# Hard attention in a graph network: the heads' picks turned one head at a time instead of packed into bits

**Trace summary.** One profiled execution on the slowest core, in us unless ns is written; L12 is line 12 of the kernel. 1 busy time (PEld: TensorE's weight loads), 2 busy tenths in 40 slices (PEclk: granted clock), 3 DMA queues, 4 the chain that ended last, 5 costly groups with the idle time before them and its releaser, 6 DMA issues.

```text
span 1165.6 us, 23245 instructions
## 1 busy us (share of the span) xinstructions
PE 885.2 (76%) x8752; PEld 601.1 (52%) x8752; DVE 878.4 (75%) x1627; ACT 729.8 (63%) x830; POOL 64.0 (5%) x122
## 2 busy tenths in 40 slices
PE   2645799999487987528899876616888888888985
PEld 2534466666334756414555443403656656656664
DVE  3968578888665566568797575518999999999992
ACT  3974667666450010616677676317898998898993
POOL 1000000000000020100111000000000100000000
PEclk9558799999798989777999897958999999999999
DMA  9900000000000000000000001991000000000000
GB/s 353 367 1 1 1 1 2 1 0 2 9 1 1 1 1 1 1 1 1 1 2 1 1 1 37 249 204 26 10 11 9 18 9 9 14 14 9 10 19 11
DMA packets 25505, 40.99 MB, mean 35 GB/s; under 512 B 2144, under 2 KB 22880, under 8 KB 23392
## 3 DMA queue, kind: packets, MB, share of 16 engines
q1 hardware_dynamic: 20848, 35.92, 9.8%
q10 hardware_dynamic: 4592, 4.20, 1.1%
HBM read 31.72 MB, written 8.39 MB: 34 GB/s over the span
## 4 chain that ended last, share of the span: by engine, by line
issue 34%; PE 19%; DVE 8%; ACT 4%; POOL 2%; DMA 1%; SPq 1%; POOLq 0%; DVEq 0%; ACTq 0%
PE psum L424 3%; PE psum L822 3%; PE psum L824 3%; DVE arena L1140 2%; PE psum L1026 1%; PE psum L1027 1%; PE psum L1028 1%; PE psum L803 1%; PE psum L810 1%; PE psum L1012 1%; DVE arena L1157 1%; DMA qk_rows<-arena 1%; PE psum L1016 1%; POOL arena L1474 1%; DVE arena L1153 1%
## 5 line engine op out<-in xcount | busy, mean ns | idle before, releaser
L1435 ACT ACTIVATE arena<-arena,row_min 128x2048 fp8e4<-128x2048 f32 x128 | 253.5, 1996 | 39.2 <-DVE row_min L1400 37.2
L1339 PE MATMUL psum<-arena 128*128 128x512 f16 x512 | 149.5, 398 | 77.6 <-DVE row_min L1400 45.9
L1400 DVE CUSTOM_DVE_ANT_0 arena<-psum,arena 128x1024 f32<-128x1024 f32 x128 | 156.1, 1221 | 13.3 <-PE psum L1339 11.6
L1400 DVE CUSTOM_DVE_ANT_0 arena<-psum,arena,row_min 128x1024 f32<-128x1024 f32 x128 | 163.8, 1281 | 1.4 <-PE psum L1339 0.3
L1352 PE MATMUL psum<-head_bit,arena 128*128 128x128 bf16 x2048 | 126.5, 220 | 3.5 <-issue 3.2
L1352 PEld LDWEIGHTS psum<-head_bit,arena 128*128 128x128 fp8e4 x2048 | 117.9, 98 | 20.1 <-issue 16.5
L1339 PEld LDWEIGHTS psum<-arena 128*128 (+1 forms) x512 | 38.5, 100 | 118.3 <-issue 62.7
L598 PE MATMUL psum<-arena 128*128 128x512 f16 (+1 forms) x384 | 95.4, 387 | 4.2 <-POOLq L140 4.2
L1362 PEld LDWEIGHTS psum<-arena 128*128 128x128 fp8e4 x2048 | 77.0, 99 | 41.1 <-issue 32.5
L424 PE MATMUL psum<-arena 128*128 128x256 f16 (+2 forms) x480 | 79.7, 324 | 13.0 <-ACT arena L1238 4.5
L1362 PE MATMUL psum<-arena 128*128 128x64 f16 x2048 | 83.6, 195 | 5.7 <-DVE arena L1409 4.7
(11 more groups left out here) (223 smaller groups left out, 1811.9 us busy)
## 6 DMA issues: line engine op xcount, KB each, us to landing
arena<-adj SPq DMA_DIRECT2D x16, 1024.0 KB, 8.0
qk_rows<-arena SPq DMA_DIRECT2D x16, 256.0 KB, 6.3
arena<-qk_rows SPq DMA_DIRECT2D x16, 256.0 KB, 5.1
arena<-x ACTq DMA_DIRECT2D x1, 2048.0 KB, 26.8
arena<-qk_rows SPq DMA_DIRECT2D x16, 128.0 KB, 4.5
x_save<-arena SPq DMA_DIRECT2D x1, 2048.0 KB, 11.6
arena<-qk_rows SPq DMA_DIRECT2D x4, 512.0 KB, 11.6
arena<-x_save SPq DMA_DIRECT2D x16, 128.0 KB, 2.0
```

The source lines that it names most:

```text
L1339: last = pe.matmul(psum[:, 2 * buf + c, :], q4[:, h, bass.ds(n * P, P)], k4[:, h, HB * q + CH * c:HB * q + CH * c + CH], start=True, stop= ...
L1400: dve.tensor_tensor_reduce(ms[h % 4][:, q], psum[:, 2 * buf:2 * buf + 2, :].rearrange("p a b -> p (a b)"), m3[par][:, HB * q:HB * q + HB], ...
L1435: act.activation(picks[par][:, h].rearrange("p (a b) -> p a b", a=2), ms[h % 4], ACT.Sign, bias=row_min[:, 1, h:h + 1], scale=-1.0, satura ...
```

**Starting point.**

| | before |
|---|---|
| median of 3 runs | 1167.99 us |
| profiled execution, its own time | 1167.4 us |
| its span | 1165.6 us |
| TensorE matmul, busy | 885.2 us (76%) |
| VectorE, busy | 878.4 us (75%) |
| ScalarE, busy | 729.8 us (63%) |
| GpSimd, busy | 64.0 us (5%) |
| score matmuls L1339, x512 (two for each scan) | 149.5 us |
| pack matmuls L1352, x2048 | 126.5 us |
| values matmuls L1362, x2048 | 83.6 us |
| unpack L1409, x128 | 54.1 us |
| byte copies L1441, x64 | 37.8 us |
| masks L1448, x16 | 31.9 us |

**Reference program.**

```python
Q, K, V = ((x @ W.T).reshape(n, 8, 32).transpose(1, 0, 2) for W in (WQ, WK, WV))
attn = jnp.einsum('hqd,hkd->hqk', Q, K) * SCALING + (Q @ we.T + be)
attn = jax.nn.softmax(attn + jnp.where(adj > 0, 0.0, -jnp.inf), axis=-1)
hard = (attn == jnp.max(attn, axis=-1, keepdims=True)).astype(jnp.float32) / HEADS
out = jnp.einsum('hqk,hkd->hqd', hard, V)
```

**Modification.** The bit packing goes. Picks become 0 or 1 (one as an 8-bit float): ScalarE writes those of six heads by an Exp of scaled differences, GpSimd those of heads 2 and 6 by a comparison. TensorE turns a head's picks with eight transposes of 128x128 16-bit elements, each holding two neighbouring 8-bit picks, into PSUM bank 6; ScalarE copies the 1024 16-bit elements back into one of four buffers, and the values matmul reads every second byte of it. The mask moves from ScalarE to GpSimd. The value rows are laid out by even and odd keys to match. Drains of the values follow one step behind instead of two.

```diff
+        turned = [at(o, [N // 2], U16) for o in (A_F + 16384, A_F + 18432, A_W)] + [turned_last[:]]
+        NO_EDGE, SCORE_UP, FAR = 2.0 ** 42, 2.0 ** 84, 2.0 ** 125
+        ONE_F8 = 56.0
+        ON_POOL = (2, 6)
+        PE_TURN = tuple(2 * h + 8 for h in range(H))
+        PE_VALUES = tuple(2 * h + 11 for h in range(H))
+        ACT_TAKE = 3
...
         def l3_tensor(pe):
-                def pack(g):
...
+                def turn(d, h):
+                    if h in ON_POOL:
+                        need(pe, gp_ok, n * NP - NP * d + ON_POOL.index(h) + 1)
+                    else:
+                        need(pe, pick_ok, n * NA - NA * d + ON_ACT.index(h) + 1)
+                    need(pe, kept_ok, n * H - H * d + h)
+                    bank = psum[:, 6, :].bitcast(F16)
+                    for b in range(N // 2 // P):
+                        last = pe.transpose(bank[:, P * b:P * b + P],
+                                            picks[(par + d) % 2][:, h, 2 * P * b:2 * P * b + 2 * P].bitcast(F16), ident16[:])
+                    last.then_inc(turn_ok, 1)
 
                 def values(d, h):
-                    need(pe, up_ok, n * 8 - 8 * d + h + 1)
+                    need(pe, kept_ok, n * H - H * d + h + 1)
...
+                    picked = turned[h % 4].bitcast(F8)
                     for j in range(T):
-                        last = pe.matmul(psum[:, 7, 64 * h:64 * h + 64], hb[h % 2].bitcast(F8)[:, P * j:P * j + P],
+                        c = 2 * P * (j // 2) + j % 2
+                        last = pe.matmul(psum[:, 7, 64 * h:64 * h + 64], picked[:, c:c + 2 * P - 1:2],
                                          G[:, j, :, DH * h:DH * h + DH], start=(j == 0), stop=(j == T - 1))
...
                 for s in range(16):
                     if has(n, 0):
                         scores(s)
+                    for d in (1, 0):
+                        for h in range(H):
+                            if PE_TURN[h] == s + 16 * d and has(n, d):
+                                turn(d, h)
+                            if PE_VALUES[h] == s + 16 * d and has(n, d):
+                                values(d, h)
...
         def l3_vector(dve):
-                def unpack(d, h):
...
         def l3_scalar(act):
+                def pick(h):
                     need(act, tt_ok, n * 16 + SECOND[h] + 1)
...
+                    act.activation(picks[par][:, h].rearrange("p (a b) -> p a b", a=2), ms[h % 4], ACT.Exp,
+                                   bias=row_min[:, 1, h:h + 1], scale=-1.0, saturate=False).then_inc(pick_ok, 1)
+
+                def keep(d, h):
+                    need(act, turn_ok, n * H - H * d + h + 1)
+                    need(act, av_ok, n * H - H * d + h - 3)
+                    act.activation(turned[h % 4], psum[:, 6, :].bitcast(U16), ACT.Copy).then_inc(kept_ok, 1)
...
                 for h in range(H):
+                    if has(n, 0) and h in ON_ACT:
+                        pick(h)
+                    if h < 3 and has(n, 1):
+                        keep(1, H - 3 + h)
+                    if h >= 3 and has(n, 0):
+                        keep(0, h - 3)
+                    if h == ACT_TAKE and has(n, 1):
+                        take(1)
...
         def l3_pool(pool):
+            for n in range(T):
+                if n >= 1 and n + 1 < T:
+                    mask(n + 1)
+                for h in ON_POOL:
+                    pick(n, h)
+                if n:
+                    add_up(n - 1)
```

More of the change, by code:

```diff
@@ L111, in adjacency_net @@
         ones16 = sb("ones16", [P, P], F16)
-        head_bit = sb("head_bit", [P, H, P], BF16)
+        turned_last = sb("turned_last", [P, N // 2], U16)
         wsc = sb("wsc", [P, 6, 9], F32)
@@ L191, in load_pool @@
             nc.gpsimd.tensor_scalar(off_diag[:], ident32[:], -1.0, 1.0, ALU.mult, ALU.add).then_inc(consts_ok, 1)
-            for h in range(H):
-                nc.gpsimd.tensor_scalar(head_bit[:, h], ident32[:], 2.0 ** h, 0.0, ALU.mult, ALU.add
-                                        ).then_inc(consts_ok, 1)
             pool.wait_ge(wmax_ok, 1)
@@ L301, in load_vector @@
                 row_stats(dve, fronts[0], t)
-            dve.wait_ge(consts_ok, 6 + H)
+            dve.wait_ge(consts_ok, 6)
         def set_diagonal_aside(dve):
@@ L1229, in l3_linear @@
                 last = product(pe, psum[:, 4 + t // 2, D * (t % 2):D * (t % 2) + D],
-                               lambda hl, k: hT[g % 2][:, hl, k, P * t:P * t + P], lambda hl, k: wsv[:, hl, k])
+                               lambda hl, k: hT[g % 2][:, hl, k, 2 * P * (t // 2) + t % 2:2 * P * (t // 2) + 2 * P:2],
+                               lambda hl, k: wsv[:, hl, k])
             return last
@@ L1294, in adjacency_net @@
         m3 = [at(A_F + 8192 * b, [N], F32) for b in range(2)]
-        hb = [at(A_F + 16384 + 2048 * b, [N], U8) for b in range(2)]
-        bits = at(A_W, [N], U8)
+        turned = [at(o, [N // 2], U16) for o in (A_F + 16384, A_F + 18432, A_W)] + [turned_last[:]]
         o_hl = at(A_W + 2048, [2, D], F32)
@@ L1303, in adjacency_net @@
         picks = [at(A_SG + 16384 * b, [H, N], F8) for b in range(2)]
[L1304 to L1307, removed]
+        picks_u8 = [at(A_SG + 16384 * b, [H, N], U8) for b in range(2)]
+        sc_ok, tt_ok, pick_ok, gp_ok, turn_ok, kept_ok, av_ok, oa_ok, od_ok, m3_ok = (
+            sem("l3_" + n) for n in ("scores", "row_min", "picks_act", "picks_pool", "turned", "turned_kept", "values",
+                                     "out_hi", "out", "mask"))
         xt_ld, st_ok = [sem("l3_x0"), sem("l3_x1")], [sem("l3_stored0"), sem("l3_stored1")]
         gate_v, gate_t = sem("dve_gate"), sem("pe_gate")
-        gate_p3 = sem("l3_pool_gate")
         row_min = sb("row_min", [P, 2, H], F32)
         PS_OFF = (0, 1)
+        NO_EDGE, SCORE_UP, FAR = 2.0 ** 42, 2.0 ** 84, 2.0 ** 125
+        ONE_F8 = 56.0
+        ON_POOL = (2, 6)
+        ON_ACT = tuple(h for h in range(H) if h not in ON_POOL)
+        NA, NP = len(ON_ACT), len(ON_POOL)
+        PE_TURN = tuple(2 * h + 8 for h in range(H))
+        PE_VALUES = tuple(2 * h + 11 for h in range(H))
+        ACT_TAKE = 3
         def steps(eng, step):
@@ L1323, in steps @@
             step(T, T // 2, 0)
-            step(T + 1, T // 2, 1)
         def l3_tensor(pe):
@@ L1341, in scores @@
                     last.then_inc(sc_ok, 1)
-                def pack(g):
-                    need(pe, sg_ok, n * 8)
-                    need(pe, pe_ok, n * 4 - 4 + g)
-                    pe.sem_inc(gate_t, 1)
[L1348 to L1354, removed]
+                def turn(d, h):
[4 more added lines that the diff above has]
+                    need(pe, kept_ok, n * H - H * d + h)
+                    pe.sem_inc(gate_t, 1)
+                    bank = psum[:, 6, :].bitcast(F16)
[3 more added lines that the diff above has]
+                    last.then_inc(turn_ok, 1)
                 def values(d, h):
-                    need(pe, up_ok, n * 8 - 8 * d + h + 1)
+                    need(pe, kept_ok, n * H - H * d + h + 1)
                     if h == 0:
@@ L1368, in step @@
                         scores(s)
[L1369 to L1377, removed]
+                    for d in (1, 0):
[4 more added lines that the diff above has]
+                                values(d, h)
             pe.wait_ge(lay_ld, 16 * 8 * C)
             steps(pe, step)
-        PE_PACK, PE_VALUES = (4, 7, 9, 11), (14, 15, 16, 17, 18, 19, 20, 21)
-        DVE_UNPACK, ACT_TAKE, ACT_MASK = (11, 12, 13, 14, 15, 16, 17, 18), 1, 5
         def l3_vector(dve):
@@ L1392, in scan @@
                     if q == 0:
-                        need(dve, sg_ok, n * 8 + h - 3)
+                        o, d = (h - 4, 0) if h >= 4 else (h + 4, 1)
+                        if o in ON_POOL:
+                            need(dve, gp_ok, n * NP - NP * d + ON_POOL.index(o) + 1)
+                        else:
+                            need(dve, pick_ok, n * NA - NA * d + ON_ACT.index(o) + 1)
                     else:
@@ L1401, in scan @@
                                              psum[:, 2 * buf:2 * buf + 2, :].rearrange("p a b -> p (a b)"),
-                                             m3[par][:, HB * q:HB * q + HB], 1.0, -0.5 * NEG if q == 0 else row_min[:, 0, h:h + 1],
+                                             m3[par][:, HB * q:HB * q + HB], SCORE_UP,
+                                             FAR if q == 0 else row_min[:, 0, h:h + 1],
                                              ALU.add, ALU.min, row_min[:, q, h:h + 1]).then_inc(tt_ok, 1)
-                def unpack(d, h):
[L1406 to L1414, removed]
-                        scan(s)
[L1416 to L1421, removed]
+                if has(n, 0):
+                    for s in range(16):
+                        scan(s)
+            dve.tensor_scalar(sc[:, 6:7], kG[:, WV:WV + 1], 1.0 / 8, None, ALU.mult).then_inc(l3c, 1)
```

(43 more changed lines are left out.)

**Effect.** Slower: a run takes 6.0% more time than it did.

| | before | after |
|---|---|---|
| median | 1167.32 us (10 runs, 1161.22 to 1173.09) | 1236.0 us (10 runs, 1234.13 to 1239.52) |
| ratio to before, 95% interval | | 1.0599 (1.0574 to 1.0623) |
| span of the profiled execution | 1165.6 us | 1232.3 us |
| TensorE matmul, busy | 885.2 us | 826.8 us |
| VectorE, busy | 878.4 us | 839.8 us |

What follows compares the result with a forecast made beforehand. The last stage was taken to be bound by a loop through the one bank of turns, its step 3.5 us longer: 1168 + 53 over 15 steps - 11 at the end = 1210 us, range 1172 to 1245.

Steps and rivals of the forecast that it cites:

- a loop through one PSUM bank: Last stage: pick, copy, turn, scores, two scans and handoffs take 6.9 us from a scan's end to the fourth after, not 4.7.
- three rounds of 6.9 and one of 5.7: Last stage's step: rounds of 6.9 us, one in four relieved to 5.7, come to 26 us, 53 us more over 15 steps.
- The end: From the last scan to the kernel's end: 25 us before, some 14 after, so 11 us come back.
- One relief: Last stage: heads on GpSimd relieve one loop in four, from 6.9 us to 5.7 or so.
- that GpSimd's mask and picks would fit in the slack: Last stage: GpSimd's mask and picks should fit in the slack; no size was given.
- The opposite way: Last stage: overlooked slack lets ScalarE run at 20.7 us a step; 16 steps give 29 us, end 11: 1128 us; faster 0.12.

**Why the prediction was right, and where its sizes were off.**

- **Main cause: a loop through one PSUM bank and three engines that work in order.** The forecast was that the step would go from 22.5 to 26 us, though TensorE and VectorE have less work and ScalarE no more, because the copy of a turned head stands on ScalarE behind a pick that waits for a late scan, the next turn waits for that copy to free the bank, and the scores of a coming scan stand behind that turn. The trace shows one round of it at 6.94 us per four scans (forecast 6.9), where four scans alone take 4.7. Shown by two edits that add and remove nothing: with the copies moved ahead of the picks on ScalarE the kernel took 1188.4 us, with the turns moved two scans later on TensorE 1188.6, both for 1236.0. So the loop is worth 47 us over the limit next in line.
- **The time, 1210 us forecast for 1236.0, missed mainly on the step: 26.0 us against 27.35.** Three parts. The forecast's own terms, three rounds of 6.9 and one of 5.7, make 26.4 and were put down as 26; with GpSimd's picks cut to a quarter the step at the full clock was 26.52, so the loop's size was right. GpSimd's picks add 0.6 (27.12 less 26.52, both at the full clock), and the slower clock in some steps 0.2 (27.35 less 27.12). Over 15 steps that is 20 us. The last tile's own scans, which the forecast left out, were drawn out as well: from the first scan's start to the last one's they take 27.07 us (from 1187.31) for 20.41 (from 1118.47), 6.7 more. The end gave 2.2 us less than forecast, and the stage's first scan started 3.2 us earlier.
- **One relief came out in size, not for the reason given.** The forecast was that heads on GpSimd relieve one loop in four, to 5.7 us. In the changed kernel a step at the full clock is rounds of 7.53, 6.93, 6.93 and 5.73 us, so one in four is that short. But these rounds run through the picks of heads 7, 1, 3 and 5, which are all ScalarE's; GpSimd's only lengthen the first, which is 7.03 us with short picks on GpSimd. What shortens the last is the order of the scans: the second half of head 7 is the last scan of a step and comes one scan earlier than the pattern of the others. That the sum of the step fits so well is in this part luck.
- **The step that failed outright: that GpSimd's mask and picks would fit in the slack.** The mask does, with 1.97 us. The pick takes 7.16 us where the scans that need its buffer leave 4.7. No row of the kernel before had GpSimd on 2048 elements; the nearest were 128 elements in 0.30 us and a two-operand addition of 256 in 0.73 us, and the second, scaled by size, would have said 5.8. With the loop as it is this costs little: VectorE waits 1.6 us at most for it, and a pick over a quarter of the keys, of 2.00 us, left the time at 1236.0, as VectorE then waited that much longer for scores (75.1 us for 60.3 in 260 us) and the clock was low in more of the steps. With the copies moved ahead it is the limit, 2.7 us twice a step, and it is why the kernel then stays 1.7% above the one before: with short picks as well it took 1139 to 1154 us. The chain of waits gave GpSimd's pick 6% of the span, more than any other line, and making it short was worth nothing: on a loop the chain shows one of several ways round. The Trainium skill says in the GPSIMD Engine Reference, section "4.1 Engine selection", that one-input elementwise work on GpSimd is roughly line-rate. The mask agrees (2048 elements in 1.97 us), the pick doesn't (7.16 us), and the measurement decides.
- **The end: 11 us forecast, 8.8 found.** After the last scan the changed kernel needs 16.6 us for the 25.4 of before; the forecast had 14. Part of it is that the last transposes take 1.01 us for eight and the values 1.06, where at the full clock of the steps before they took 0.61 and 0.64.
- **The opposite way, 1128 us with ScalarE as the limit at 20.7 us a step,** didn't come by the change. With the copies ahead of the picks and GpSimd's picks over a quarter of the keys, which leaves work out, the step was 21.06 us and the kernel took 1139 to 1154 us, some 2% under the one before. So ScalarE's work fits in a step shorter than that of before, and the order and GpSimd's picks hide it; whether the whole work can be done in that time is not shown, as no run made GpSimd's full pick faster or put it elsewhere.

**What to carry to other kernels.**

Fewer busy microseconds on the busiest engines say nothing where engines work in order and share one buffer: follow one item round (who frees the buffer, what stands ahead of that instruction in its queue, and what that waits for), add the durations, and compare with the time that the bounding engine takes for the same stretch. If the round is longer, move one instruction in one queue, so that what frees the buffer no longer stands behind something that waits for newer work; it cost nothing here and was worth 47 us. Before work goes to GpSimd, look for a row of the same size and types, not only of the same instruction.

**What the runs showed of the hardware that was not expected.**

GpSimd's tensor_scalar took 1.97 us for 2048 bytes to 32-bit floats with a constant and a per-row addend, and 7.16 us for 2048 32-bit floats to bytes with a per-row operand, whether it compared or subtracted; 512 elements of the latter took 2.00 us.

TensorE's clock didn't answer alike to the same pause. Two of the changed kernel's turns, one step apart, each after 3.14 us without work:

```profile
986.63 0.61 PE L1355 MATMUL psum<-ident,arena 128*128 128x128 f16 x8 [3.14 <-ACT arena L1429]
...
1013.75 1.01 PE L1355 MATMUL psum<-ident,arena 128*128 128x128 f16 x8 [3.14 <-ACT arena L1429]
```

The first ran at the full 2.4 GHz, the second at 1.2, and that step became 27.98 us for 27.12. The windows around them show the granted clock (the column after POOL):

```profile
950.00:1000.00 50.00, 28.20 (x409) 18.10 (x406) 36.09 (x60) 36.79 (x29) 31.36 (x8) 1.00 0.03 8
1000.00:1050.00 50.00, 30.12 (x410) 19.65 (x409) 34.03 (x57) 36.55 (x28) 30.32 (x11) 0.93 0.03 10
```

From 1013 to 1018 us it is 0.50, the lower level. With TensorE on the loop, a slower clock lengthens the step. That the pauses bring the slower clock is not shown by their length alone: from 860 to 1120 us the granted clock was 1.00 with the copies ahead and short picks on GpSimd, where TensorE's longest wait was 1.4 us, but 0.97 with the turns two scans later, where it was 1.8, as in the changed kernel, where it was 3.1.
